# A transformer block with three experts: the second expert layer restricted to the two chosen experts, with the first and last stages reordered

### What does this kernel compute?

```python
x = x + tanh(g_xattn[0]) * xattn(layernorm(x), ctx, ctx, pos, mask, Wq, Wk, Wv, Wo)
h = layernorm(x)
# _L0_ffn_ref(h, ...)
gate_scores = softmax(concat([h, modality_ratio], -1) @ gate_w + gate_b)
top_val, top_idx = jax.lax.top_k(gate_scores, TOP_K)            # TOP_K = 2 of 3
top_val = top_val / (jnp.sum(top_val, axis=-1, keepdims=True) + 1e-08)
pre = jnp.einsum('bsd,edf->ebsf', h, w1) + b1[:, None, None, :]
act = jnp.stack([jnp.tanh(pre[0]), gelu(pre[1]), silu(pre[2])])
expert_out = jnp.einsum('ebsf,efd->ebsd', act, w2) + b2[:, None, None, :]
for i in range(TOP_K):
    j = top_idx[:, 0, i]                                        # per batch, token 0
    moe_out = moe_out + top_val[..., i:i + 1] * expert_out[j, batch_idx]
x = x + tanh(g_ffn[0]) * moe_out
```

### What does the change do?

The second layer computes 16 tiles in place of 24. For each batch, slot 0 and slot 1 hold the two chosen experts: VectorE overlays one expert's activations with another's where a mask says so (`copy_predicated`), and TensorE reads the expert's number from a row in SBUF into a register (`value_load`), which gives the address of w2 in a matrix buffer that holds all three w2. The four result banks of the second layer rotate. The first matrix of expert 0 is loaded and split a second time. The context comes to the kernel already transposed by the host in place of being transposed by TensorE; the order of key and value tiles is `TILE_ORDER`, four value tiles are computed in units 1 to 4 in place of two in units 3 and 5, keys and values have a scratch tensor each with one store per tile and two loads per unit, and the drain orders the norm's steps in another way. The router waits once per group of independent steps.

```diff
-TILES_A = 4 * B - 2
-VALUES_IN = (LAG_S - 2, LAG_S)
-VALUES_AT = (LAG_S, LAG_P)
+TILE_ORDER = "KKVKVKV" * 4 + "VVVV"
+TILES_A = 28
+VALUES_IN = (1, 2, 3, 4)
+VALUES_AT = (2, 3, 4, 5)
 KV_FIRST = 3
+KV_AT = 3
...
-LN_FROM = 5
+LN_AT = (9, 11, 13, 16)
+X_AT = 20
...
+EXPERT_ORDER = ((0, 0), (0, 1), (1, 0), (0, 2), (1, 2), (1, 1), (0, 0))
+W_END = W_C + len(EXPERT_ORDER) * EC
+FIRST = [(hf, e, f) for hf in range(2) for e in ((0, 1, 2), (2, 1, 0))[hf] for f in range(EC)]
+SECOND = [(hf, slot, k) for hf in range(2) for slot in ((0, 1), (1, 0))[hf] for k in range(BH)]
...
+        w2_all = big[:, 2:2 + NX, :, :]
...
+        picked = [[block_of(5, s) for s in range(2)],
+                  [kv[:, :, :, :].rearrange("p n k d -> p n (k d)"), split[:, 0:2, :, :].rearrange("p n s d -> p (n s) d")]]
+        kept = [limit[:, 0:BH, :].rearrange("p b k -> p (b k)"), limit[:, BH:B, :].rearrange("p b k -> p (b k)"),
+                prob[:, 0, :], prob[:, 1, :]]
...
-            for s in range(2):
-                if keys:
-                    dst = kv_scratch[half * HG + k % HG, k // HG * BH:(k // HG + 1) * BH, :, s, :]
-                else:
-                    dst = kv_scratch[half * HG:(half + 1) * HG, k, :, 2 + s, :]
-                sp.dma_start(dst.rearrange("g p k -> p g k"),
-                             heads(split[:, slot, s, :].bitcast(F32))).then_inc(stored[slot], 16)
+            if keys:
+                dst = k_scratch[half * HG + k % HG, k // HG]
+            else:
+                dst = v_scratch[k, :, :, half * 512:(half + 1) * 512]
+            sp.dma_start(dst, split[:, slot, :, :].bitcast(F32)).then_inc(stored[slot], 16)
...
+        def load_kv(sp, slot, g, b):
+            sp.dma_start(kv[:, slot, 0:2, :].bitcast(F32), k_scratch[g, b // BH, :, :, b % BH * P:(b % BH + 1) * P]
+                         ).then_inc(kv_in[slot], 16)
...
+            def c_load(k):
+                if k >= NROW:
+                    sp.wait_ge(c_lo, k - NROW + 1)
+                sp.dma_start(rows[:, k % NROW, :], ctx_in[k // EC, k % EC]).then_inc(c_in[k % NROW], 16)
+            for k in range(EC):
+                c_load(k)
+                w_load(k, w_chunks[k]).then_inc(w_in[k % NW], 16)
+            for n in range(EC, W_DVE):
                 w_load(n, w_chunks[n]).then_inc(w_in[n % NW], 16)
-            for t in range(NROW, B):
-                sp.wait_ge(row_t, t - NROW + 1)
-                sp.dma_start(rows[:, t % NROW, :], ctx_in[t]).then_inc(row_in[t % NROW], 16)
+                c_load(n)
...
-                if drain and b == LAG_Y - 2:
-                    first_layer(0, 0)
-                if drain and b >= 1:
-                    h_transpose(b - 1)
                 if not drain and past == LAG_Y:
                     pe.wait_ge(u_lo, 4 * B)
                 if has(LAG_P):
                         mm = pe.matmul(obank[:, :], kv[:, bs % NKV, 2 + s, :], split[:, 1, m, :],
                                        start=(n == 0), stop=(n == 2))
                     mm.then_inc(o_done, 1)
+                if drain and b >= 1:
+                    h_transpose(b - 1)
+                if drain and b == LAG_Y - 2:
+                    first_layer(0)
...
+            second_bank = [ybank[0], ybank[1], pbank, obank]
+            def second_layer(hf, n):
+                if hf == 0 and n == 0:
+                    pe.wait_ge(w_lo, W_C + 6 * EC)
+                    pe.wait_ge(picks_ok, 1)
+                pe.wait_ge((keep_lo, pick_lo)[n], (hf + 1) * EC)
+                for k in range(BH):
+                    u = (hf * 2 + n) * BH + k
+                    slot = SECOND[u][1]
+                    e = pe.value_load(pick_row[0:1, slot * B + hf * BH + k:slot * B + hf * BH + k + 1],
+                                      min_val=0, max_val=NX - 1)
                     if u < 2:
                         pe.wait_ge(y_acc, UNITS - 1 + u)
-                    else:
-                        pe.wait_ge(f_acc, u - 1)
-                    project(pe, ybank[u % 2],
-                            lambda a, c: acts(a, s)[:, c, k * P:(k + 1) * P],
-                            lambda a, c: wb[e % 2][a][:, c, :]).then_inc(f2, 1)
+                    elif u >= 4:
+                        pe.wait_ge(f_acc, u - 3)
+                    project(pe, second_bank[u % 4],
+                            lambda a, c: picked[slot][a][:, c, k * P:(k + 1) * P],
+                            lambda a, c: w2_all[:, bass.ds(e, 1), a, c * 512:(c + 1) * 512].rearrange(
+                                "p e n -> p (e n)")).then_inc(f2, 1)
...
-            for f in range(EC):
-                first_layer(1, f)
-                if f == 0:
+            for l in range(EC, NX * EC):
+                first_layer(l)
+                if l == EC:
                     router()
-                if f == 2:
+                if l == EC + 2:
                     token0()
-            for s in range(2, 2 * NX):
-                second_layer(s - 2)
-                for f in range(EC):
-                    first_layer(s, f)
-            second_layer(2 * NX - 2)
-            second_layer(2 * NX - 1)
+            for l in range(NX * EC, (NX + 1) * EC):
+                first_layer(l)
+            second_layer(0, 0)
+            second_layer(0, 1)
+            for l in range((NX + 1) * EC, 2 * NX * EC):
+                first_layer(l)
+            second_layer(1, 0)
+            second_layer(1, 1)
...
+            def c_hi_(k):
+                act.wait_ge(c_in[k % NROW], 16 * (k // NROW + 1))
+                act.activation(piece(0, k), staged(k), ACT.Copy).then_inc(c_hi, 1)
...
-                act.wait_ge(f_act, l + 1)
-                if s >= 2 and f == 0:
-                    act.wait_ge(f2, (s - 1) * 4)
-                act.activation(acts(0, s)[:, f, :], prob[:, l % 2, :], ACT.Copy).then_inc(f_hi, 1)
...
+            def pick_lo_(k):
+                hf, f = k // EC, k % EC
+                x = picked[1 - hf]
+                pool.wait_ge(pick_hi, k + 1)
+                pool.tensor_tensor(x[1][:, f, :], rot[:, f % 2, :], x[0][:, f, :].bitcast(F32),
+                                   ALU.subtract).then_inc(pick_lo, 1)
...
+            def c_lo_(k):
+                dve.wait_ge(c_hi, k + 1)
+                subtract_hi(piece(1, k), staged(k), piece(0, k), c_lo)
...
-                if drain and b >= 1:
-                    h_neg_mean(b - 1)
...
-                    if b >= 2:
-                        h_lo_(b - 2)
+                    if b >= 1:
+                        h_neg_mean(b - 1)
...
+                if drain and b >= 2:
+                    h_lo_(b - 2)
...
+            def settle():
                 dve.wait_ge(route_step, steps[0])
...
+            dve.tensor_scalar(pick_row[:, B:2 * B], in_it[:, 1, :], 1.0, None, ALU.add).then_inc(picks_ok, 1)
+            settle()
...
+            def keep(k):
+                hf, f = k // EC, k % EC
+                dve.wait_ge(f_act, hf * NX * EC + EC + f + 1)
+                dve.copy_predicated(by_batch(kept[f]), mask_of(hf, hf), by_batch(rows[:, f, :])).then_inc(f_keep, 1)
+            def keep_lo_(k):
+                hf, f = k // EC, k % EC
+                dve.wait_ge(keep_hi, k + 1)
+                subtract_hi(picked[hf][1][:, f, :], kept[f], picked[hf][0][:, f, :], keep_lo)
+            def pick(k):
+                hf, f = k // EC, k % EC
+                dve.wait_ge(f_act, hf * NX * EC + 2 * EC + f + 1)
+                dve.copy_predicated(by_batch(rot[:, f % 2, :]), mask_of(1 - hf, hf), by_batch(rows[:, f, :])
+                                    ).then_inc(f_pick, 1)
...
-            def add_expert(s):
-                for k in range(4):
-                    u, e, b = s * 4 + k, s // 2, (s % 2) * 4 + k
+            def bias(b):
+                for e in range(NX):
                     if e >= 1:
-                        dve.wait_ge(f_acc, (e - 1) * B + b + 1)
+                        dve.wait_ge(f_bias, b * NX + e)
                     dve.scalar_tensor_tensor(out=xacc[:, b, :], in0=b2row[e], scalar=coef[:, b, e:e + 1],
                                              in1=xacc[:, b, :], op0=ALU.mult, op1=ALU.add).then_inc(f_bias, 1)
-                    dve.wait_ge(f_bias, u + 1)
-                    dve.wait_ge(f2, u + 1)
-                    dve.scalar_tensor_tensor(out=xacc[:, b, :], in0=ybank[u % 2][:, :], scalar=coef[:, b, e:e + 1],
-                                             in1=xacc[:, b, :], op0=ALU.mult, op1=ALU.add).then_inc(f_acc, 1)
-            for s in range(2 * NX):
-                add_expert(s)
+            def add_slot(u):
+                hf, slot, k = SECOND[u]
+                b = hf * BH + k
+                if u % B >= BH:
+                    dve.wait_ge(f_acc, u - BH + 1)
+                else:
+                    dve.wait_ge(f_bias, (b + 1) * NX)
+                dve.wait_ge(f2, u + 1)
+                dve.scalar_tensor_tensor(out=xacc[:, b, :], in0=(ybank[0], ybank[1], pbank, obank)[u % 4][:, :],
```

(212 more changed lines are left out.)

359 lines of the change are left out of this document (199 added, 160 removed).

### What does the profiler show before the change?

The page is one execution under the profiler, slowest core; times in us unless marked ns, Lnnn a source line. Parts: engine busy times, 40 slices in busy tenths (PEclk is TensorE's granted clock), DMA queues, the critical chain, the costliest instruction groups (busy, mean ns, idle before and its releaser), DMA issues.

```text
span 771.3 us, 11298 instructions
## 1 busy us (share of the span) xinstructions
PE 734.3 (95%) x3606; PEld 612.8 (79%) x3606; DVE 549.5 (71%) x907; ACT 358.3 (46%) x956; POOL 412.7 (54%) x352
## 2 busy tenths in 40 slices
PE   4998997999999999999999999999998799899998
PEld 3876885788888888888888888888886577688886
DVE  4586679778788788888888888787889855532224
ACT  4433433454554555455454554545456655224220
POOL 5352426666566666656666665666664445145220
PEclk8899999899999999999999999999999999999999
DMA  8598675512132131131122122121222201020002
GB/s 265 170 315 211 187 211 157 147 58 82 42 97 83 28 110 57 52 102 62 54 83 82 54 82 78 58 82 55 83 64 74 82 28 42 28 55 0 1 14 96
DMA packets 67069, 70.03 MB, mean 91 GB/s; under 512 B 8016, under 2 KB 41808, under 8 KB 67024
## 3 DMA queue, kind: packets, MB, share of 16 engines
q1 hardware_dynamic: 66640, 68.46, 29.2%
q0 software_dynamic: 384, 1.05, 0.5%
HBM read 50.61 MB, written 18.87 MB: 90 GB/s over the span
## 4 chain that ended last, share of the span: by engine, by line
PE 80%; DVE 10%; DMA 3%; POOL 2%; SPq 2%; issue 1%; ACT 1%; DVEq 0%; POOLq 0%; ACTq 0%
PE y L220 32%; PE q L230 31%; PE o L549 5%; PE s L497 5%; PE pt L419 4%; PE s L499 2%; DMA kv_scratch<-split 1%; DVE scores L1176 1%; POOL prob L952 1%; DVE rot L1016 1%; DVE nmr L1157 1%; DVE rot L1015 1%; DVE rot L1017 1%; DMA rows<-in_ctx 1%; DMA wraw<-in_L_xattn_Wk 1%
## 5 line engine op out<-in xcount | busy, mean ns | idle before, releaser
L220 PE MATMUL y<-wb_hi,split 128*128 128x512 f32 x512 | 168.7, 390 | 1.6 <-DVE split L991 1.6
L230 PE MATMUL q<-xT_hi,wa_hi 128*128 128x512 f32 x352 | 145.8, 414 | 3.4 <-DVE rot L1017 2.2
L230 PE MATMUL q<-xT_hi,wa_lo 128*128 128x512 f32 x352 | 139.0, 395 | 0.0
L230 PE MATMUL q<-xT_lo,wa_hi 128*128 128x512 f32 x352 | 138.6, 394 | 0.0
L939 POOL TENSOR_TENSOR roped<-rot 128x512 f32<-128x512 f32 x59 | 76.6, 1298 | 104.5 <-DVE rot L1017 104.5
L220 PEld LDWEIGHTS y<-wb_hi,split 128*128 128x128 f32 x512 | 96.1, 188 | 21.7 <-DVE split L991 1.8
L785 ACT ACTIVATE prob<-scores,nmax 128x128 f32<-128x128 f32 x256 | 99.9, 392 | 21.6 <-DVE nmax L1120 21.6
L773 ACT ACTIVATE cT_hi<-roped 128x512 fp32r<-128x512 f32 x64 | 40.6, 634 | 148.6 <-POOL roped L939 136.3
L952 POOL TENSOR_TENSOR prob<-prob,prec 128x512 f32<-128x512 f32 x64 | 66.7, 1042 | 70.5 <-DVE prec L1134 70.5
L220 PE MATMUL y<-wb_lo,split 128*128 128x512 f32 x256 | 99.6, 389 | 0.0
L943 POOL TENSOR_TENSOR cT_lo<-roped,cT_hi 128x512 fp32r<-128x512 f32 x64 | 83.3, 1301 | 7.9 <-ACT cT_hi L773 7.9
(11 more groups left out here) (157 smaller groups left out, 1519.2 us busy)
## 6 DMA issues: line engine op xcount, KB each, us to landing
kv_scratch<-split SPq DMA_DIRECT2D x64, 256.0 KB, 3.4
kv<-kv_scratch SPq DMA_DIRECT2D x64, 256.0 KB, 2.7
wraw<-in_L_xattn_Wq SPq DMA_DIRECT2D x32, 256.0 KB
wraw<-in_L_xattn_Wo SPq DMA_DIRECT2D x32, 256.0 KB
wraw<-in_L_ffn_w SPq DMA_DIRECT2D x24, 256.0 KB
rows<-in_ctx SPq DMA_DIRECT2D x8, 256.0 KB, 4.5
wraw<-in_L_xattn_Wk SPq DMA_DIRECT2D x8, 256.0 KB
wraw<-in_L_xattn_Wv SPq DMA_DIRECT2D x8, 256.0 KB
```

The costliest lines, as they stand in the source:

```text
L220: mm = pe.matmul(bank_[:, :], stationary(s, c), moving(m, c), start=(c == 0 and n == 0), stop=(c == EC - 1 and n == 2))
L230: mm = pe.matmul(bank_[:, :].rearrange("p (b t) -> p b t", b=BH), weights[s][:, c, h * P:(h + 1) * P], source[m][:, half * BH:(half + 1) * ...
```

### How long did it take before?

| | us |
|---|---|
| median of 3 runs | 769.89 (768.31 to 774.08) |
| the profiled execution's own time | 773.39 |
| its span in the profile | 771.3 |
| TensorE (PE) busy | 734.3 (95% of the span) |
| VectorE (DVE) busy | 549.5 (71%) |
| GpSimd (POOL) busy | 412.7 (54%) |
| ScalarE (ACT) busy | 358.3 (46%) |
| bytes moved | 70.03 MB, mean 91 GB/s |

### What was expected?

The prediction took TensorE to bound the expert part; gains of 21.8 + 2.6 + 3.5 + 7 + 3 + 4 = 41.9 us against 8 us for register use gave 769.9 - 41.9 + 8 = 736 us, range 718 to 752.

### What happened to the run time?

| | before | after |
|---|---|---|
| median, us | 770.13 (768.31 to 774.08, 4 runs) | 736.91 (735.73 to 737.81, 4 runs) |
| span of the profiled execution, us | 771.3 | 736.0 |
| TensorE busy, us | 734.3 | 704.6 |
| TensorE idle, us (span less busy) | 37.0 | 31.4 |
| VectorE busy, us | 549.5 | 558.4 |

The account below looks back on a forecast made before the run.

Parts of the forecast that it names:

- eight tiles of 2.72 us: Expert part: dropping 8 of 24 second-layer tiles from TensorE, the engine that sets the end, takes off 21.8 us.
- the wait for VectorE, busy with the router, in the second layer: Expert part: the first second-layer tile's 2.6 us wait goes, as twelve more first-layer tiles stand between router and second layer.
- context transposes taken off TensorE: Eight context transposes at 0.44 us each leave TensorE, which takes off 3.5 us.
- earlier start and one store per tile: First 67 us: context without transposes and one store per tile give back about 7 of TensorE's 14 us idle.
- value tiles moved into the filling pipeline: Pipeline fill: two more value tiles move into TensorE's idle gaps (5.2 us of 42), for about 3 us.
- new order of the drain: Drain: the new order takes the wait for the norm out of the score chain, for about 4 us.
- register reads and register addresses: TensorE's 16 register reads and 192 register-addressed matmuls: half of a 1.07 us gap exposed per tile, 8 us added.
- predicated copies: The copies by mask run on VectorE, which has room there; no time was charged for them.

### Why the total was right and several of its terms were not

The forecast was 736 us, 33.9 us faster; measured were 736.9 us and 33.2 us. **The main cause is the one named first: eight of the 24 tiles of the second expert layer are no longer computed, on the engine that sets the end.** It holds to a tenth: with only these eight tiles left out of the kernel before, the drain of the attention pipeline and the expert part took 21.8 us less in the trace, and the whole 23.3 us less (20.1 to 26.5). That is about two thirds of the gain. That the other terms came out right in their sum is luck: a cost of 8 us that did not appear stood against gains forecast 6.6 us too high (41.9 us in place of 35.3).

The terms, in us:

| term | forecast | measured |
|---|---|---|
| eight tiles of 2.72 us | -21.8 | -21.8 |
| the wait for VectorE, busy with the router, in the second layer | -2.6 | -4.4 |
| context transposes taken off TensorE | -3.5 | contained in the next row; put back into the changed kernel they cost 0.6 in the trace |
| earlier start and one store per tile | -7 | -7.5 for this, the transposes and all else ahead of the drain but the tile order, not taken apart |
| value tiles moved into the filling pipeline | -3 | +2.1, together with the new turn of the tiles |
| new order of the drain | -4 | -0.8 by the traces (-2.8 by the medians) |
| register reads and register addresses | +8 | 0 |
| left over in the drain and the expert part | | -2.8, of which 2.2 are two waits that are gone |
| sum | -33.9 | -35.3 by the traces, -33.2 by the medians |

*The step that failed most is the price of the register reads.* It took a gap of 1.07 us in which TensorE only issued as the nearest row and charged half of it at each of 16 tiles. That gap has nothing to do with reads: the kernel before reads no register for a tile, and in the changed kernel, which does, the same place has 0.4 us. With the reads taken out and w2 at constant addresses the kernel took 737.9 us, no less than the 736.9 with them, and the tiles took 2.72 us in both. TensorE is busy without a break in this stretch, and the reads did not break it. The Trainium skill (Perfetto Trace Analysis, section "Tensor Engine Instruction (MATMUL, LD_WEIGHTS)") says that a matmul is pushed into a wait queue and that the sequencer is then free to fetch the next instruction; the equal times with and without reads agree with that.

*The price of the router's wait was too small by 1.8 us.* The prediction took the 2.6 us for which TensorE waited and not what followed: the 24 matmuls behind the wait took 7.34 us in place of 5.44, at a granted clock of 0.77 over that stretch; the first of them started 0.43 us apart, the later ones 0.23. With the choice of experts left out of the router, both went away together, 4.4 us in the trace (6.2 us in the whole time, 4.5 to 7.8). The wait stood in front of the third tile of the second layer, not the first, and eight more first-layer tiles stand ahead of that layer now, not twelve; neither slip touches the sum. The Trainium skill (TensorE: Matmul & The Clock Gate, section "What's actually happening") says that the array runs at 1.2 or 2.4 GHz according to how busy it was just before; here it had stood still for 2.6 us, and the trace agrees.

*The first stage and the filling of the pipeline went wrong in their parts.* The prediction expected TensorE's idle time to shrink, by about 7 us in the first 67, because the context needs no transpose and each tile one store. It did not shrink. Up to the first query projection TensorE was idle for 14.2 us before the change and for 17.2 us after; with the old turn of key and value tiles put back it was 14.0. What shrank, with that old turn and the same 30 tiles, was its busy time, from 97.6 us to 91.6. The eight context transposes account for 5.3 us of that by the trace of the kernel before; the prediction had priced them at 3.5, from a later group of rows of x, while the first five of the eight took 4.3 us alone. So about 7 us were right as a sum and not in their cause.

Whether the transposes' time was worth anything stays open. With eight such groups put back into the changed kernel it took 736.6 us, as fast as without: TensorE waits for VectorE there (15.4 us in two lines), and the added work shortened these waits. But these groups stood at other places than the old ones and waited for no context rows, and none were put back beside the strict turn, where TensorE waits less.

The change also reordered the key and value tiles, four keys in every seven tiles in place of a strict turn of key and value, and moved two more value tiles behind the first stage, to fill idle time there. The filling pipeline did take them in, for 0.3 us. But in the first stage the value tiles stood 7.6 us for VectorE (3.8 with strict turn), two tiles behind such waits took 4.2 and 4.4 us in place of 2.9 to 3.0, and the balance is a loss: with the strict turn put back the changed kernel took 734.9 us and reached the drain 2.1 us earlier. What gained ahead of the drain is the rest (no transposes, the context's earlier start, a second buffer for rotated keys, one store per tile), 7.5 us together. Which of them it was, no run here tells apart.

*The drain's order was overrated.* The wait for the norm did leave the score chain, and the wait of TensorE for the probabilities fell from 4.9 to 1.2 us. But its other waits there, for the normed rows of ScalarE and the low parts of VectorE, grew from 3.9 to 6.2 us. Putting the old order back cost 0.8 us in the trace and 2.8 us in the medians; the intervals of the two ratios to the kernel before overlap, so its size stays open between these. Two waits of the kernel before, of 1.1 us each (for ScalarE's normed rows, and the 1.07 us gap), are gone in the changed kernel even with the old order put back. They make up most of the 2.8 us left over in the table; the prediction did not have them.

The forecast of the predicated copies held: each takes about 0.75 us on VectorE, which stood idle for TensorE or ScalarE between them.

### What carries over to other kernels?

Work taken off the engine that sets the end, in a stretch where nothing interrupts it, is worth its full duration; here the forecast held to a tenth of a microsecond. In a stretch where several engines wait for each other (a first stage, a drain), the idle time of one of them or the length of what it loses says little: name the wait that would end last once the change is in, because the gain stops there. A wait of TensorE of some microseconds can cost more than its length, because the matmuls behind it can run slower: look at their durations too. And a sum that comes out right says nothing of its terms until each has been changed alone.

### What did the runs show of the hardware?

- A TensorE that reads a register from SBUF ahead of each tile and takes the address of its moving operand from it in all 12 matmuls runs them at 2.72 us a tile, the same as with constant addresses.
- A wait of 2.6 us in front of TensorE cost 4.4 us, as the matmuls behind it ran at a granted clock of 0.77 for 7.34 us. Not every wait does that: in the first stage of the same kernel the twelve matmuls behind a wait of 3.3 us took 3.03 us, at a granted clock of 1.00.
- `copy_predicated` over 128 x 512 float32 elements, with a mask broadcast along 128 of them, took 0.74 to 0.75 us, as long as VectorE's multiply-and-add of that size with a PSUM operand (0.75 us):

```profile
L1393 DVE COPY_PREDICATED rot<-s,rows 128x512 f32<-128x512 int32 x8 | 6.0, 753 | 10.6 <-ACT rot L914 10.6
L1457 DVE SCALAR_TENSOR_TENSOR xacc<-y,scores,xacc 128x512 f32<-128x512 f32 x8 | 6.0, 750 | 10.3 <-PE y L253 10.3
```
